# A mixture-of-experts block and a gated recurrence on one core: masked branches left out of the plan, and the feed-forward products placed anew

### What does this kernel compute?

```python
mask = np.ones((E, L)); mask[1, L//3:2*(L//3)] = 0.0; mask[2, :L//3] = 0.0
for e in range(E):                                   # E = 4
    h = gelu(x @ ew1[e] + eb1[e])                    # 256 -> 1024
    y = h @ ew2[e] + eb2[e]                          # 1024 -> 256
    out = out + w_be[:, e] * mask[e] * y             # w_be: top-2 gate weights
x = x + out + gelu(x @ sw1 + sb1) @ sw2 + sb2        # shared branch

def step(h, xs):                                     # 1024 steps, one after the other
    z = sigmoid(xzt + h @ U_z + vz)
    r = sigmoid(xrt + h @ U_r + vr)
    hh = tanh(xht + r * h @ U + vh)
    return (1 - z) * h + z * hh
x = x + scan(step, ...)
```

### What does the change do?

A branch that is masked for a whole chunk is left out of that chunk's tiles: branch 2 in chunks 1 to 4, branch 1 in chunks 6 to 9. These eight chunks have 32 tiles each and the seven others of chunks 1 to 15 have 40. The placement is made for each number of tiles: window 1 of steps 0 to 58 takes two products (one where rows are turned), and what is left over, 19 products for 32 tiles and 51 for 40, is spread evenly over window 0 of these 59 steps. A window 0 without one gets an idle product of 256 columns, written beside the sum in the bank of y_ps. The sum is added to x at step 59, and the projections come in steps 60 to 63.

```diff
+    USED = [[e for e in (FIRST_BRANCHES if c == 0 else range(BR)) if any(on for *_, on in token_ranges(c, e))]
+            for c in range(CH)]
+    FIRST_USE = [min(c for c in range(CH) if e in USED[c]) for e in range(BR)]
+    TILES = [[(e, j) for e in USED[c] for j in range(HT)] for c in range(CH)]
...
+    RESIDUAL_STEP = CT - 5
+    def side_plan(tiles):
+        slots = {(t, w): [] for t in range(CT) for w in range(2)}
+        for slot in TURNS:
+            slots[slot].append((TURN, 0, 0))
+        units = []
+        for i in range(tiles + LAG):
+            if i < tiles:
+                units += [(UP, i, 0), *([(IDLE, i, 0)] if i < LAG else []), (UP, i, 1)]
+            if i == LAG:
+                units += [(BIAS, 0, 0), (BIAS, 0, 1)]
+            if i >= LAG:
+                units += [(DOWN, i - LAG, 0), (DOWN, i - LAG, 1)]
+        extra = len(units) - sum(2 - len(slots[t, 1]) for t in range(RESIDUAL_STEP))
+        for t in range(RESIDUAL_STEP):
+            if (t + 1) * extra // RESIDUAL_STEP > t * extra // RESIDUAL_STEP:
+                slots[t, 0].append(units.pop(0))
+            while units and len(slots[t, 1]) < 2:
+                slots[t, 1].append(units.pop(0))
...
-    for t in range(CT):
         for w in range(2):
-            while units and len(SIDE[t, w]) < 1 + w:
-                SIDE[t, w].append(units.pop(0))
-                DOWN_STEP = t
...
+            def idle_beside_y(columns):
+                mm(y_ps[:, KC * COLS:KC * COLS + columns], ident16[:, :], keep_warm[:, 0:columns],
+                   start=False, stop=True, skip_group_check=True)
...
                 if real == 0 or c == CH - 1:
                     for _ in range(1 + window - turning):
-                        idle(IDLE_FILL[window])
+                        if window == 0 and t < RESIDUAL_STEP:
+                            idle_beside_y(IDLE_FILL[0])
+                        else:
+                            idle(IDLE_FILL[window])
```

More of the change, by code:

```diff
@@ L72, in moe_gru_kernel @@
     FIRST_BRANCHES = [e for e in (0, 1, 3, 4, 2) if any(on for *_, on in token_ranges(0, e))]
-    TILES = [[(e, j) for e in (FIRST_BRANCHES if c == 0 else range(BR)) for j in range(HT)] for c in range(CH)]
+    USED = [[e for e in (FIRST_BRANCHES if c == 0 else range(BR)) if any(on for *_, on in token_ranges(c, e))]
+            for c in range(CH)]
+    FIRST_USE = [min(c for c in range(CH) if e in USED[c]) for e in range(BR)]
+    TILES = [[(e, j) for e in USED[c] for j in range(HT)] for c in range(CH)]
     TILE0 = [sum(map(len, TILES[:c])) for c in range(CH + 1)]
@@ L85, in moe_gru_kernel @@
     UP, DOWN, BIAS, TURN, PROJECT, IDLE = "up", "down", "bias", "turn", "project", "idle"
-    SIDE = {(t, w): [] for t in range(CT) for w in range(2)}
     TURNS = [(t, 1) for t in range(1, CT, STEPS)]
[L88 to L97, removed]
@@ L98, in moe_gru_kernel @@
-    for t in range(CT):
-        for w in range(2):
-            while units and len(SIDE[t, w]) < 1 + w:
-                SIDE[t, w].append(units.pop(0))
-                DOWN_STEP = t
[L103 to L116, removed]
+    RESIDUAL_STEP = CT - 5
[17 more added lines that the diff above has]
+                slots[t, 1].append(units.pop(0))
+        assert not units
+        gelu_steps = {}
+        for (t, w), some in slots.items():
+            for kind, i, k in some:
+                if kind == UP and k == 1:
+                    gelu_steps.setdefault(t + w, []).append(i)
+        for w in range(2):
+            left = [(g, m, k) for g in ((C,), (R, Z))[w] for m in range(KC) for k in range(KC)]
+            for t in range(RESIDUAL_STEP + 1, CT):
+                while left and len(slots[t, w]) < 1 + w:
+                    slots[t, w].append((PROJECT, *left.pop(0)))
+            assert not left
+        return slots, gelu_steps
@@ L119, in moe_gru_kernel @@
+    PLANS = {tiles: side_plan(tiles) for tiles in set(map(len, TILES[1:]))}
+    SIDE = [PLANS[len(TILES[min(c + 1, CH - 1)])][0] for c in range(CH)]
+    GELU_STEP = [PLANS[len(TILES[min(c + 1, CH - 1)])][1] for c in range(CH)]
     SEEDS = {(24, 0): (C, 0), (26, 0): (C, 1), (24, 1): (R, 0), (26, 1): (R, 1), (28, 1): (Z, 0), (30, 1): (Z, 1)}
@@ L419, in _ @@
                 if c < CH - 1:
-                    for i in GELU_STEP.get(t, ()):
+                    for i in GELU_STEP[c].get(t, ()):
                         gelu(c + 1, i)
@@ L694, in up @@
                 if k == 0:
-                    if c <= 1 and j == 0:
+                    if j == 0 and (c <= 1 or c == FIRST_USE[e]):
                         pe.wait_ge(up_in[e], 16)
@@ L824, in side @@
             def side(c, t, window):
-                for what, *of in SIDE[t, window]:
+                for what, *of in SIDE[c][t, window]:
                     if what == TURN:
@@ L854, in side @@
                             project(c + 1, g, m, k)
-                real = 0 if c == CH - 1 else sum(what != TURN for what, *_ in SIDE[t, window])
+                real = 0 if c == CH - 1 else sum(what != TURN for what, *_ in SIDE[c][t, window])
                 turning = (t, window) in TURNS
```

### Where does the old version spend its time?

The page is one execution under the profiler, slowest core; times in us unless marked ns, Lnnn a source line. Parts: engine busy times, 40 slices in busy tenths (PEclk is TensorE's granted clock), DMA queues, the critical chain, the costliest instruction groups (busy, mean ns, idle before and its releaser), DMA issues.

```text
span 1900.5 us, 102803 instructions
## 1 busy us (share of the span) xinstructions
PE 1876.4 (99%) x42993; PEld 1728.7 (91%) x42994; DVE 1191.2 (63%) x8422; ACT 693.7 (37%) x3785; POOL 199.6 (11%) x515
## 2 busy tenths in 40 slices
PE   8999999999999999999999999999999999999998
PEld 8999999999999999999999999999999999999766
DVE  5566666666666666666666666665666666666555
ACT  4333333333333333333333333333333333333222
POOL 0110101101020110101101011010101101011000
PEclk9999999999999999999999999999999999999999
DMA  8000000000000000000000000000000000000000
GB/s 317 3 4 5 5 4 5 5 4 5 5 5 5 4 5 5 4 5 5 4 5 5 4 5 5 4 5 5 4 5 4 5 5 4 5 5 4 5 5 4
DMA packets 16910, 23.69 MB, mean 12 GB/s; under 512 B 3584, under 2 KB 15159, under 8 KB 16444
## 3 DMA queue, kind: packets, MB, share of 16 engines
q1 hardware_dynamic: 15280, 17.05, 2.6%
q10 hardware_dynamic: 1164, 0.07, 0.0%
HBM read 15.01 MB, written 2.10 MB: 9 GB/s over the span
## 4 chain that ended last, share of the span: by engine, by line
PE 96%; DVE 1%; ACT 1%; issue 1%; DMA 0%; SPq 0%; DVEq 0%
PE up_ps L699 19%; PE y_ps L717 19%; PE z_ps L821 16%; PE r_ps L821 13%; PE c_ps L821 13%; PE r_ps L800 6%; PE c_ps L800 3%; DVE h_cur L626 1%; PE up_ps L649 1%; ACT rc_tanh_ps L395 1%; PE c_ps L733 1%; PE z_tanh_ps L739 1%; PE r_ps L733 1%; PE z_ps L733 1%; PE y_ps L728 1%
## 5 line engine op out<-in xcount | busy, mean ns | idle before, releaser
L699 PE MATMUL up_ps<-feat,up_w 128*128 128x128 f32 x2528 | 517.8, 302 | 0.0
L717 PE MATMUL y_ps<-hidden,down_w 128*128 128x128 f32 x2528 | 513.4, 300 | 0.0
L797 PEld LDWEIGHTS <-u_high 128*128 128x128 f16 x4096 | 399.3, 97 | 8.2
L626 DVE TENSOR_TENSOR_SCAN h_cur<-rc_tanh_ps,blend 128x8 f32<-128x8 f32 x1024 | 177.4, 173 | 364.5 <-ACT rc_tanh_ps L395 363.0
L395 ACT ACTIVATE rc_tanh_ps<-r_ps 128x4 f32<-128x4 f32 x1024 | 161.8, 158 | 574.8 <-PE r_ps L821 574.7
L699 PEld LDWEIGHTS up_ps<-feat,up_w 128*128 128x128 f32 x2528 | 362.5, 190 | 1.0 <-ACT hidden L389 0.6
L717 PEld LDWEIGHTS y_ps<-hidden,down_w 128*128 128x128 f32 x2528 | 361.2, 190 | 0.4
L821 PEld LDWEIGHTS r_ps<-h_cur,u_mid 128*128 128x128 f16 x4096 | 252.3, 96 | 118.1 <-issue 51.9
L821 PE MATMUL r_ps<-h_cur,u_mid 128*128 128x20 bf16 (+5 forms) x4096 | 338.1, 179 | 0.0
L821 PE MATMUL z_ps<-h_cur,u_mid 128*128 128x20 bf16 (+5 forms) x4096 | 337.6, 179 | 0.0
L821 PE MATMUL z_ps<-h_cur,u_high 128*128 128x20 bf16 (+5 forms) x4096 | 336.5, 178 | 0.0
(11 more groups left out here) (145 smaller groups left out, 3742.6 us busy)
## 6 DMA issues: line engine op xcount, KB each, us to landing
up_w<-in_L_cond_ew SPq DMA_DIRECT2D x4, 1024.0 KB, 9.5
down_w<-in_L_cond_ew SPq DMA_DIRECT2D x4, 1024.0 KB, 10.4
x_rows<-in_x SPq DMA_DIRECT2D x8, 256.0 KB, 4.9
out<-out_rows SPq DMA_DIRECT2D x128, 16.0 KB, 1.8
up_w<-in_L_cond_sw SPq DMA_DIRECT2D x1, 1024.0 KB, 12.3
down_w<-in_L_cond_sw SPq DMA_DIRECT2D x1, 1024.0 KB, 13.1
cf<-in_L_cond_C_r SPq DMA_DIRECT2D x1, 256.0 KB, 9.3
cf<-in_L_cond_C_z SPq DMA_DIRECT2D x1, 256.0 KB, 9.5
```

The lines of the kernel that those rows point to most:

```text
L626: dve.tensor_tensor_scan(h_cur[:, 0, :], cand, blend[:, :], 0.0, ALU.mult, ALU.add).then_inc(part_ready, 1)
L699: last = mm(up_ps[n % 2][:, 0:COLS], up_w[:, e, k, j * P:(j + 1) * P], feat[:, k, c * COLS:(c + 1) * COLS], start=(k == 0), stop=(k == KC ...
L717: last = mm(y_ps[:, m * COLS:(m + 1) * COLS], down_w[:, e, j, m * P:(m + 1) * P], hidden[:, n % TILES_HELD, :], start=False, stop=(m == KC ...
L797: pe.ldweights(w[:, g, k, m * P:(m + 1) * P])
```

### How fast was the old version?

| | |
|---|---|
| median of 3 runs | 1903.41 us (1901.71 to 1906.19) |
| the profiled execution | 1902.25 us, span 1900.5 us, mean granted TensorE clock 0.998 |
| TensorE matmul busy | 1876.4 us (99%), 42993 instructions |
| VectorE, ScalarE, GpSimd busy | 1191.2 us (63%), 693.7 us (37%), 199.6 us (11%) |
| products up (up_ps, L699) | 517.8 us busy, 19% of the chain that ended last |
| products down (y_ps, L717) | 513.4 us busy, 19% of that chain |
| z, r, candidate products (L821) | 16%, 13%, 13% of that chain |

### What happened to the run time?

Change in run time: -0.35%.

The changed kernel takes 1897.82 us (median of 7, against 1903.41 us), 0.9965 of the time before with an interval of 0.9951 to 0.998. One of the 7 executions, 2289.26 us at a mean granted clock of 0.666, is left out of the ratio. The profiled execution took 1897.0 us, with a span of 1895.2 us against 1900.5 us.

What follows compares the result with a forecast made beforehand. The recurrence, 1024 chained steps of about 1.80 us, was taken to bound the kernel. Emptying 346 more first side windows at 0.027 us each saves 9.3 us, giving 1894.1 us, range 1890.5 to 1900.5.

Steps and rivals of the forecast that it cites:

- The first side window costs, the second doesn't: Tanh of r to candidate's: 0.91 us with a product, 0.88 with an idle one; candidate's to next tanh of r: 0.89 either way.
- TensorE's queue is late by some hundredths: Before the candidate's first product: p_cur done at 701.36, weights loaded 701.32 to 701.42, product starts at 701.43.
- The count and the size: In 15 chunks with side work, 346 more steps have an idle first side window, 0.027 us each, 9.3 us.
- the gelus keep their distance of more than a step: In the new queue order, gelus stay over a step from the products that depend on them; no cost was counted.
- its strongest way to a slower end: A product queued ahead of its gelu or scaling stalls TensorE: 0.1 us every third step, about 1925 us; slower: chance 0.04.

### Why was the prediction right, and where it missed?

The prediction named 1894.1 us, 9.3 below the time before; 1897.82 us were measured, 5.6 below. The main cause of the gain is that 360 fewer of the steps' first side windows (between the products of z and the candidate's) hold a feed-forward product. In each, the candidate's tanh comes 0.025 us sooner behind the tanh of r: 9.0 us over the trace. A wait that the new order makes, 0.40 us in seven chunks, takes 2.8 us of it back, and 0.8 us more are lost in the second side windows (between the candidate's products and r's of the next step) without a cause shown.

- **The first side window costs, the second doesn't.** The prediction read from the trace 0.91 us with a product and 0.88 us with an idle one in the first window, and 0.89 us with or without two products in the second. This held. The means after are 0.908 and 0.883 us. With the branches left out alone, placed as before, all the work left out was left out too, yet the kernel took 1901.02 us against 1903.07 us. Its trace has 88 more of the first windows emptied. Their sum is 0.5 us lower, or 2.0 us without the 1.5 us that two falls of TensorE's clock cost there; 88 times 0.025 us are 2.2.
- **TensorE's queue is late by some hundredths.** The prediction saw that the candidate's weights were in only after p_cur, its input from VectorE, was ready. This held, and the experiments give its shape. Two idle products in the emptied windows cost nothing (0.882 us; the candidate's weights loaded 0.133 us behind the first side weights). Three cost 0.045 us in each (0.928 us, at 0.242 us behind), and the kernel took 1913.09 us. A float32 product lies between (0.218 us behind, 0.908 us), just past the point from which the queue is the later.
- **The count and the size.** The prediction had 346 more windows without anything and 0.027 us for each, 9.3 us. The count of products is 360 fewer, as 14 more windows hold one of the start-up's idle products, which cost as little as the fill (0.884 us). The cost of one is 0.025 us, and so 9.0 us. That the product comes this near the forecast's is in part luck, as the count was 14 short and the price 0.002 us high.
- **The step that failed: "the gelus keep their distance of more than a step".** In the plan for 40 tiles tile 1's second product up now lies in the second window of step 2, so its gelu runs behind the candidate's tanh of step 3. Tile 3's first product, which needs the same bank, lies in the second window of step 3 itself. TensorE waits there for the gelu, with r's products of the next step behind it: 1.29 us from the candidate's tanh to the tanh of r in place of 0.89, seven times, 2.8 us. With one idle product more in that plan, which moves tile 3 to the first window of step 4, the wait is gone in all seven chunks and the kernel took 1894.12 us. Of these 3.7 us 2.8 are the wait's; its trace also has the first tanh of r 1.1 us sooner, which varies from trace to trace, so that this time meets the 1894.1 us named is in part luck. The prediction named this very mechanism as its strongest way to a slower end, but priced it at 0.1 us in every third step and held it unlikely; it came seldom and large. The start-up of a plan, where the tiles stand closest as nothing comes down yet, had to be walked through slot by slot: there two products and an idle one lie between tile 1's last product up and tile 3's first. In the steady state six products lie between, and no step showed a wait.
- **What is left open.** The sum over the second windows is 3.6 us longer than before, 0.8 beyond the seven waits. With the wait undone 0.5 us of it was left (914.88 us against 914.41 before), and with the new placement of all five branches none (6.0 us for 15 waits of 0.40). No run tells what it is, or whether it is more than the spread between executions. The start up to the first tanh of r varies by more than a microsecond between traces (53.93 to 55.32 us).

The two parts of the change need each other. The placement alone, with all five branches, takes the product out of only eight first windows a chunk and pays the wait 15 times: 1905.42 us against 1903.07 us, a difference within the noise, but its trace has 2.8 us gained in the first windows and 6.0 us lost in the second. The branches alone leave most products of the first windows where they were.

### What carries over to other kernels?

Price side work by the wait it sits in, not by its busy time: here 123 us of busy time left out moved the span by 5 us, and only what stood in the window with no slack counted. Measure the slack by filling the window with idle work of growing length until the chain moves, and compare where the next weights are loaded, not the sum of the fill's length. When a queue is spread anew, check each pair of a product and the consumer that frees its buffer at the plan's first steps, for every variant of the plan.

### What did the runs show of the hardware?

- From the load of the first side weights to that of the weights behind it, one idle bfloat16 product of 256 columns holds TensorE's queue for 0.025 us, two for 0.133 and three for 0.242; a float32 product of 128 columns, which the profile records as two products, holds it for 0.218 us. So all but the last of a row cost the queue some 0.11 us each, and the last is nearly free: the next weights are loaded while it streams.
- The product behind starts 0.11 us behind the start of its weights' load, or 0.053 us behind the end of VectorE's instruction that makes its input, whichever is later.
- With the branches left out but the rest placed as before, the stretch at a chunk's end in which the side windows held only idle products (384 columns twice and 256) and projections was followed, in two of eight cases, by 3.4 us at the lower clock, 0.5 of full speed (1.2 GHz), and 0.9 to 1.0 us lost each time. Over the 28 us ahead of the first fall TensorE was busy 26.65 us and its weight loads 20.90; in the same stretch of the changed kernel, whose real products are spread to step 58, it was 27.79 and 24.66 us, and the clock kept 1.00 from 60 to 1890 us. The page "TensorE: Matmul & The Clock Gate" of the Trainium skill, section "What's actually happening", has the clock follow how busy TensorE has recently been; these two stretches agree in their order.
